# Differences of h and candidate, and the sum of both cells' outputs, moved from GpSimd to VectorE

**Profiler page.** One profiled execution on the slowest core, in us unless ns is written; L12 is line 12 of the kernel. 1 busy time (PEld: TensorE's weight loads), 2 busy tenths in 40 slices (PEclk: granted clock), 3 DMA queues, 4 the chain that ended last, 5 costly groups with the idle time before them and its releaser, 6 DMA issues.

```text
span 1290.0 us, 11651 instructions
## 1 busy us (share of the span) xinstructions
PE 1275.7 (99%) x3774; PEld 575.9 (45%) x3774; DVE 1043.9 (81%) x1660; ACT 688.5 (53%) x1015; POOL 63.6 (5%) x58
## 2 busy tenths in 40 slices
PE   8999999999999999999999999999999999999998
PEld 5444444444444444444444444444444444444444
DVE  7466666752796979898989889798979897997997
ACT  6656565200464646555655556465556464564653
POOL 0000000000000100000000000001000001000100
PEclk9999999999999999999999999999999999999999
DMA  9888889946636335333633443354326334534100
GB/s 304 305 306 305 306 294 315 304 152 242 220 139 229 114 139 163 131 137 109 219 138 115 161 172 115 139 163 146 124 105 216 124 133 142 185 114 148 65 17 10
DMA packets 65366, 224.59 MB, mean 174 GB/s; under 512 B 6480, under 2 KB 16144, under 8 KB 57104
## 3 DMA queue, kind: packets, MB, share of 16 engines
q1 hardware_dynamic: 59360, 218.73, 48.8%
q10 hardware_dynamic: 5936, 5.03, 1.3%
HBM read 219.44 MB, written 4.29 MB: 173 GB/s over the span
## 4 chain that ended last, share of the span: by engine, by line
PE 89%; DVE 6%; DMA 2%; issue 1%; ACT 1%; ACTq 0%; DVEq 0%; POOL 0%; POOLq 0%; PEldq 0%
PE bank L646 47%; PE bank L550 16%; PE bank L576 13%; PE bank L634 3%; PE bank L670 3%; DVE big L1390 2%; DVE big L1382 2%; PE bank L681 2%; PE bank L676 1%; DMA ring<-in_adjT 1%; PE bank L683 1%; PE bank L558 1%; PE bank L538 1%; ACT big L937 0%; DMA big<-guard_scratch 0%
## 5 line engine op out<-in xcount | busy, mean ns | idle before, releaser
L646 PE MATMUL bank<-big,h 128*128 128x512 f32 x1536 | 694.8, 593 | 3.8 <-DVE big L1390 2.7
L937 ACT ACTIVATE big<-big,vecs 128x512 f32<-128x512 f32 x768 | 499.3, 713 | 301.0 <-DVE big L1382 250.3
L1390 DVE TENSOR_TENSOR big<-big 128x1536 f32<-128x1536 f32 x256 | 447.7, 1749 | 14.3 <-ACT big L937 14.3
L646 PEld LDWEIGHTS bank<-big,h 128*128 128x128 f32 x1536 | 289.8, 190 | 376.7 <-issue 354.3
L1382 DVE TENSOR_SCALAR big<-big,caps 128x512 f32<-128x512 f32 x768 | 357.4, 519 | 9.2 <-ACTq L929 8.7
L576 PE MATMUL bank<-ring,h 128*128 128x512 f32 x484 | 239.2, 593 | 0.9 <-ACT sup L888 0.9
L550 PE MATMUL bank<-ring,S 128*128 128x512 f32 x512 | 222.0, 593 | 2.4 <-DMA ring<-in_adjT 2.4
L821 ACT ACTIVATE big<-ring 128x1024 fp8e4<-128x1024 f32 x128 | 131.3, 1053 | 49.6 <-DMA ring<-in_adjT 47.7
L550 PEld LDWEIGHTS bank<-ring,S 128*128 128x128 f32 x512 | 96.3, 190 | 121.6 <-issue 113.6
L576 PEld LDWEIGHTS bank<-ring,h 128*128 128x128 f32 x484 | 90.5, 190 | 109.7 <-issue 109.7
L945 ACT ACTIVATE S<-bank,small 128x512 f32<-128x512 f32 x30 | 19.0, 683 | 121.8 <-PE bank L681 121.8
(11 more groups left out here) (178 smaller groups left out, 421.5 us busy)
## 6 DMA issues: line engine op xcount, KB each, us to landing
ring<-in_adjT SPq DMA_DIRECT2D x249, 512.0 KB, 4.9
big<-in_adjT SPq DMA_DIRECT2D x64, 1024.0 KB, 4.6
big<-rden_scratch SPq DMA_DIRECT2D x8, 768.0 KB, 11.3
big<-guard_scratch SPq DMA_DIRECT2D x7, 768.0 KB, 8.3
big<-in_adjT SPq DMA_DIRECT2D x7, 512.0 KB, 6.4
x_scratch<-work ACTq DMA_DIRECT2D x8, 256.0 KB, 5.3
big<-x_scratch SPq DMA_DIRECT2D x8, 256.0 KB, 4.1
out<-big ACTq DMA_DIRECT2D x7, 256.0 KB, 5.2
```

The lines of the kernel that those rows point to most:

```text
L646: last = nc.tensor.matmul(bank[k][:, :], h[:, it, :], wgt[:, T % RING, k, :], start=(it == 0), stop=(it == NT - 1))
L937: nc.scalar.activation(expo[:, T % 2, k, :], args[:, T % 2, k, :], ACT.Exp, bias=scores[:, it, k:k + 1]).then_inc(e_ready, 1)
L1390: nc.vector.tensor_tensor(wgt[:, T % RING, :, :], expo[:, T % 2, :, :], edges[:, None, :].to_broadcast([P, HEADS, CH]), ALU.mult).then_inc ...
```

**Starting point.**

| what | value |
|---|---|
| time, median of 3 runs | 1290.59 us (1289.66 to 1292.03) |
| profiled execution: time, span | 1291.86 us, 1290.0 us |
| TensorE matmul (PE) busy | 1275.7 us (99%) |
| VectorE (DVE) busy | 1043.9 us (81%), 1660 instructions |
| ScalarE (ACT) busy | 688.5 us (53%) |
| GpSimd (POOL) busy | 63.6 us (5%), 58 instructions |
| the chain that ended last | PE 89%, DVE 6%, DMA 2% |

**Reference program.**

```python
def _gru_cell(x, hstate, Wih, Whh, bih, bhh):
    gi = x @ Wih.T + bih
    gh = hstate @ Whh.T + bhh
    ir, iz, inn = jnp.split(gi, 3, axis=1)
    hr, hz, hn = jnp.split(gh, 3, axis=1)
    r = jax.nn.sigmoid(ir + hr)
    z = jax.nn.sigmoid(iz + hz)
    n = jnp.tanh(inn + r * hn)
    return (1.0 - z) * n + z * hstate
...
node_support = node_adj_norm @ h            # adj without its diagonal
edge_output = _gru_cell(node_support, h, edge_Wih, edge_Whh, edge_bih, edge_bhh)
edge_support = _gat_head(h, node_adj_norm, edge_adj_norm, gat_W[0], gat_a[0])
for i in range(1, HEADS):
    edge_support = edge_support + _gat_head(h, node_adj_norm, edge_adj_norm, gat_W[i], gat_a[i])
edge_support = edge_support / HEADS
node_output = _gru_cell(edge_support, h, node_Wih, node_Whh, node_bih, node_bhh)
return de[:, None] * edge_output + dn[:, None] * node_output
...
h = jnp.maximum(_layernorm(x, axis=-1), 0.0)
x = x + _L0_gnn_ref(h, adj, L0_gnn_W, L0_gnn_b)
h = jnp.maximum(_layernorm(x, axis=-1), 0.0)
x = x + _L1_gnn_ref(h, adj, adj, ...)
```

**Change tried.** VectorE forms both differences and the sum, in the same places of its own order of tiles (behind the tile's `weights`) as GpSimd had in its own. GpSimd keeps the diagonal's blocks only. The wait for the output before (`y_ready`) falls away in `difference`, as VectorE itself writes that output.

```diff
--- before.py
+++ after.py
@@ -1400,6 +1400,10 @@
                 own.step(nc.vector.scalar_tensor_tensor(cand, gate_r, 1.0, cand, ALU.add, ALU.mult))
                 nc.vector.tensor_tensor(cand, cand, bank[b][:, :], ALU.add).then_inc(pre_ready, 1)
 
+            def difference(n, c):
+                dve.wait_ge(cand_ready, n)
+                nc.vector.tensor_tensor(mix, hTc[c % 2], cell_n, ALU.subtract).then_inc(diff_ready, 1)
+
             def mixture(n, dst, twice=False):
                 dve.wait_ge(diff_ready, n)
                 dve.wait_ge(act_gate, n * 2)
@@ -1432,8 +1436,13 @@
                     if it == 8:
                         dve.wait_ge(act_gate, 4 * c - 1)
                         before_tanh(2 * c, IN_N)
+                    if it == 11:
+                        difference(2 * c, c - 1)
                     if it == 12:
                         mixture(2 * c, mix)
+                    if it == 13:
+                        dve.wait_ge(y_ready, 2 * c)
+                        nc.vector.tensor_tensor(mix, mix, y_edge, ALU.add).then_inc(ysum_ready, 1)
                     if it == 19:
                         output(c - 1)
                 if it == edge_at(c) + 3:
@@ -1442,6 +1451,8 @@
                 if it == edge_at(c) + 4:
                     dve.wait_ge(act_gate, 4 * c + 1)
                     before_tanh(2 * c + 1, IN_N)
+                if it == edge_at(c) + 7:
+                    difference(2 * c + 1, c)
                 if it == edge_at(c) + 8:
                     mixture(2 * c + 1, y_edge, c == NC - 1)
 
@@ -1606,12 +1617,6 @@
                 blocks = a4[:, n % RING, :, :].rearrange("p r (b j) -> p (r b) j", j=P)[:, ::QT + 1, :]
                 nc.gpsimd.tensor_tensor(blocks, blocks, offI[:, None, :].to_broadcast([P, GRP, P]), ALU.mult).then_inc(own_clean, 1)
 
-            def difference(n, c):
-                pool.wait_ge(cand_ready, n)
-                if n > 1:
-                    pool.wait_ge(y_ready, n - 1)
-                nc.gpsimd.tensor_tensor(mix, hTc[c % 2], cell_n, ALU.subtract).then_inc(diff_ready, 1)
-
             for s in range(NT + own_at(1), NT + own_at(1) + QT, GRP1):
                 clean_support(s)
             clean(0)
@@ -1619,14 +1624,6 @@
                 c, it = T // NT, T % NT
                 if T + 8 < NS and (T + 8) % NT == (T + 8) // NT * GRP and T + 8 >= NT:
                     clean((T + 8) // NT)
-                if c > 0:
-                    if it == 11:
-                        difference(2 * c, c - 1)
-                    if it == 13:
-                        pool.wait_ge(y_ready, 2 * c)
-                        nc.gpsimd.tensor_tensor(mix, mix, y_edge, ALU.add).then_inc(ysum_ready, 1)
-                if it == edge_at(c) + 7:
-                    difference(2 * c + 1, c)
                 for s in plan[T + 4] if T + 4 < NS else ():
                     if own_tile(s) and s % GRP1 == 0:
                         clean_support(s)
```

**Estimate beforehand.** TensorE was taken to bound the kernel; VectorE's 7.3 us gain lay off its path, so only 0.8 us of at most 2.4 us would reach the end, giving 1289.8 us, range 1288.0 to 1291.6 us.

**After the run.** The edit hardly moved the run time (-0.31%).

The kernel went from 1291.02 to 1287.20 us (medians of 7 runs each), a ratio of 0.9969 with a 95% interval of 0.9958 to 0.9980. It is 3.8 us faster, where the prediction said no change that matters.

The account below looks back on a forecast made before the run.

Parts of the forecast that it names:

- The bottleneck: In the sweep over 256 tiles TensorE bounds the kernel, busy 862.99 of 870 us from 420 us on.
- the exchange: Each of 22 moved operations takes about 1.02 us of delay from VectorE and gives it 0.69 us of work.
- No new wait: At VectorE's new operations: the candidate is there before VectorE asks for it, so no wait is added.
- The case feared most: Additions land where VectorE's lead is smallest, GpSimd didn't slow the clamps, all 15.1 us come through: 1305.7 us; slower, chance 0.08.
- the ceiling of 2.4 us: Ahead of the last 70 us, at most 2.4 us of TensorE's 7.01 idle us can be won.
- the estimate of 0.8 us: The part of the 2.4 us of TensorE's waits for weights that reaches the end, estimated at 0.8 us.
- The last 70 us: They hold 4.64 of TensorE's 7.01 idle us; their closing code is left alone, so nothing was counted as winnable there.
- VectorE's gain: If all 22 operations collide, VectorE gains 7.3 us, which is not on the path that sets the end.

**Why the prediction was wrong.**

The main cause: 22 operations of GpSimd, on data whose readers never had to wait, each held up one of VectorE's clamps by about 1.03 us; the trace of the kernel before shows all 22. VectorE makes the weights that TensorE multiplies, and at some ten tiles its lead over TensorE was too short for that; TensorE waited 3.8 us in all. With the differences and sums left out on both engines, so without the holds and without the work, the kernel took 1287.5 us; with 22 operations of GpSimd of the same size on other data put beside it, 1290.8 us, the time of the kernel before (a ratio of 1.0005, 0.9996 to 1.0014).

**What held.** The bottleneck was named rightly: TensorE, with VectorE behind it. So was the exchange, an operation on VectorE of 0.69 us (measured 0.68 us) for a hold of 1.02 us: with GpSimd's clearing of the diagonal's blocks kept at its old places the clamps took 22.3 us less than before, and 22 x 1.02 is 22.4 us. No new wait arose: VectorE stood idle for 0.0 us before its new operations. The case feared most, that VectorE's 15.1 us come through, did not happen: leaving that work out altogether gave 1287.5 us against 1287.2 us with it.

The page "SBUF — State Buffer" of the Trainium skill, section "Who interferes with whom", says that VectorE and GpSimd share a pair of ports, that `tensor_scalar` may use it, and that whichever comes second is blocked for the other's whole instruction. The trace agrees: a clamp, a `tensor_scalar` of 0.48 us, takes about 1.51 us when it starts into a GpSimd operation of 1.27 us. The first clamp beside it keeps its 0.48 us, and GpSimd's clearing (1.27 us alone) takes up to 2.3 us when it starts beside VectorE's product of weights.

**What failed: the ceiling of 2.4 us, and with it the estimate of 0.8 us.** The prediction let at most 2.4 us be won and took 0.8 us of them; 3.8 us were won. The ceiling was read as stretch minus TensorE's busy time from 420 us on, less the idle time of the last 70 us. Two things are wrong with the ceiling, and one with the part of it that was taken.

- Busy time hides part of every wait. A matmul of 512 columns is put down with 0.593 us, but the next one starts after 0.429 us when nothing delays it. The first 0.16 us of any wait is therefore counted as busy, and a wait under 0.16 us, or the spacing of 0.53 us in place of 0.43 us that follows a wait, isn't seen at all. So of 3.8 us won, the idle time in front of these matmuls shows 1.7 us. The page's group of them before (busy us, mean ns of one | idle us):

```profile
L646 PE MATMUL bank<-big,h 128*128 128x512 f32 x1536 | 694.8, 593 | 3.8 <-DVE big L1390 2.7
```

and after:

```profile
L646 PE MATMUL bank<-big,h 128*128 128x512 f32 x1536 | 693.0, 593 | 2.1 <-DVE big L1390 0.9
```

The idle time falls from 3.8 to 2.1 us. Busy time fell too, from 694.8 to 693.0 us for the same 1536 matmuls: that was waiting. In the chain of waits of the kernel before the same thing shows as six matmuls that take 2.84 us and not 2.58 us, with no gap:

```profile
1242.20 2.84 PE bank L646 x6
1245.04 0.01 issue
1245.06 2.84 PE bank L646 x6
```

and in the chain after:

```profile
1245.84 2.58 PE bank L646 x6
```

- The last 70 us were taken as untouched since the closing code is, but they begin inside the sweep: waits of 0.74 us at 1239 to 1246 us lay there, and all went.
- The part of 0.8 us had no row behind it and was too small even by idle time: in the 800 us ahead of the last 70 TensorE's busy time rose from 797.6 to 799.3 us, so some 1.6 of the 2.4 us went. VectorE's gain was said to lie off the path that sets the end, as TensorE ran on with almost no gap; at the ten tiles it lay on it.

The page "Perfetto Trace Analysis" of the Trainium skill, section "Tensor Engine Instruction (MATMUL, LD_WEIGHTS)", says that a matmul's end in the profile is estimated and not observed; that agrees with the durations of 0.593 us at a spacing of 0.429 us here.

**What would have shown it.** The waits of TensorE's weight loads for VectorE's product stood in the profile before, 38 of them. The view of waits of the kernel before (us in total, times, longest):

```profile
PEld bank L646 <- DVE big L1390: 21.8, 38, 1.8
```

and after:

```profile
PEld bank L646 <- DVE big L1390: 8.4, 17, 1.7
```

Some 0.24 us of each is the usual pause between two such loads, so the sum isn't the loss, but 38 is the number of loads for which VectorE's product came last, even where that cost nothing. Likewise the chain that ended last ran for 6% of the span, some 77 us, through VectorE, against 3% after; in the sweep alone VectorE's clamps and products made up 6.3% of it before, and the products 0.4% after. Such a share says that the lead was used up again and again, though each wait looks small.

**A gap left.** The cost isn't a sum over the operations. VectorE's own work alone costs nothing (1287.2 against 1287.5 us), GpSimd's holds alone some 3.4 us (1290.8 against 1287.5 us; 3.7 us if each is set against the kernel before on its own chip), and both together 9.5 us (1296.9 us). This fits a lead that is spent before anything shows. So do the two largest waits: in their chunks a hold by the clearing followed at once on one by a moved operation, and three clamps took 3.3 us, while the clearing's own holds at the old places, with the 22 gone, brought back 0.07 us. A third such pair, at 426 us, was followed by a wait of only 0.2 us, so the pair alone does not set the size. VectorE's work done twice cost 1.8 us, less than the holds of like length; the traces put this to the places at which the two strike, which was not tested apart.

**What to carry to other kernels.**

An operation of GpSimd that nobody waits for isn't free: look at what VectorE does beside it, and charge the lengthening to VectorE at that tile. Measure the room left on a full TensorE by the spacing of its matmuls' starts and not by one minus its busy share. And where one engine lives on its lead over another, ask at which tiles the lead runs out, since the same microsecond costs nothing at most tiles and all of itself at a few.

**What the runs showed of the hardware that was not expected.**

- Which of the two engines pays depends on who starts first. A clearing of 1.27 us that had begun first lengthened a product of weights (1.75 us alone) to 1.89 us before, and to 2.2 us in the kernel in which GpSimd only waited at the old places; beside products that had begun first it was the clearing that took up to 2.3 us, and the product kept its 1.75 us. VectorE's products with an operand from a PSUM bank (0.68 us) ran beside the clearing without any lengthening.
- After each wait for the weights TensorE's second matmul starts 0.53 us after the first and not 0.43 us, so that a wait costs some 0.1 us more than its own length.
